# Attention and the expert stage of a two-layer block in one program, with the first chunk's head of the expert stage inside the last attention unit

**Profile.** The page is one execution under the profiler, slowest core; times in us unless marked ns, Lnnn a source line. Parts: engine busy times, 40 slices in busy tenths (PEclk is TensorE's granted clock), DMA queues, the critical chain, the costliest instruction groups (busy, mean ns, idle before and its releaser), DMA issues. The chain is left out here.

```text
span 2683.0 us, 36351 instructions
## 1 busy us (share of the span) xinstructions
PE 2459.2 (92%) x13932; PEld 1486.0 (55%) x13932; DVE 902.8 (34%) x2007; ACT 1500.9 (56%) x2169; POOL 411.5 (15%) x443
## 2 busy tenths in 40 slices
PE   5989399996968888999999999999986999999999
PEld 3767288884546642222222222222225888888888
DVE  3656322224747872211311121021004333344332
ACT  0323022222536677999999999999982322322321
POOL 0144400005524430000100100010001000000000
PEclk7999599997989988999999999999997999999999
DMA  4952366663202243111311230010004000000000
GB/s 167 430 200 85 139 239 233 234 208 88 62 29 102 99 137 96 47 43 49 93 55 43 65 84 21 17 46 23 5 7 174 24 21 4 24 24 24 24 8 9
DMA packets 109760, 233.78 MB, mean 87 GB/s; under 512 B 17268, under 2 KB 55412, under 8 KB 106756
## 3 DMA queue, kind: packets, MB, share of 16 engines
q1 hardware_dynamic: 103444, 214.68, 23.8%
q0 software_dynamic: 6144, 16.79, 2.0%
HBM read 133.89 MB, written 97.58 MB: 86 GB/s over the span
## 5 line engine op out<-in xcount | busy, mean ns | idle before, releaser
L1640 ACT ACTIVATE pq_prob<-pq_ps 128x1024 f32<-128x1024 f32 (+3 forms) x1152 | 986.4, 1135 | 35.9 <-PE pq_ps L1485 29.9
L1503 PE MATMUL pq_ps<-pq_prob,s_vx 128*17 128x512 f32 (+3 forms) x4608 | 569.7, 566 | 11.2 <-POOL pq_prob L1354 8.3
L1485 PEld LDWEIGHTS pq_ps<-pq_qst,pq_kst 50*128 50x128 f32 x2304 | 208.5, 184 | 578.9 <-ACT pq_prob L1640 529.2
L1485 PE MATMUL pq_ps<-pq_qst,pq_kst 50*128 50x512 f32 (+3 forms) x2304 | 493.6, 467 | 24.4 <-ACT pq_prob L1640 13.3
L1354 POOL TENSOR_SCALAR_AFFINE_SELECT pq_prob<-pq_prob 128x512 f32<-128x512 f32 x128 | 85.5, 669 | 899.9 <-ACT pq_prob L1640 899.9
L1768 DVE COPY pq_o_sb<-pq_ps 128x512 f32<-128x512 f32 x32 | 22.0, 686 | 536.3 <-PE pq_ps L1503 535.9
L1774 DVE RECIPROCAL pq_out_n<-pq_den 128x512 f32<-128x512 f32 x32 | 107.3, 3352 | 282.1 <-DMA pq_den<-den 282.1
L1503 PEld LDWEIGHTS pq_ps<-pq_prob,s_vx 128*17 128x17 f32 x4608 | 76.6, 95 | 157.6 <-issue 126.5
L762 ACT ACTIVATE ex_hid<-ex_u,ex_w 128x256 f32<-128x256 f32 x78 | 32.7, 470 | 216.6 <-PE ex_u L723 216.6
L2076 ACT ACTIVATE f_ha<-f_up 128x512 f32<-128x512 f32 x96 | 57.4, 598 | 169.7 <-PE f_up L2002 169.7
L723 PE MATMUL ex_u<-ex_xT,ex_w 128*128 128x256 f32 x624 | 142.9, 383 | 0.0
(11 more groups left out here) (323 smaller groups left out, 3621.3 us busy)
## 6 DMA issues: line engine op xcount, KB each, us to landing
xs<-l_zeros SPq DMA_DIRECT2D x16, 2176.0 KB, 48.7
ex_w<-w2s SPq DMA_DIRECT2D x39, 640.0 KB, 5.8
ex_w<-in_w SPq DMA_DIRECT2D x39, 514.0 KB, 3.9
ex_xt<-xs SPq DMA_DIRECT2D x39, 256.0 KB, 2.8
xs<-ex_y SPq DMA_DIRECT2D x39, 256.0 KB, 2.4
kT<-pq_turned SPq DMA_DIRECT2D x8, 1024.0 KB, 4.3
qT<-pq_turned SPq DMA_DIRECT2D x8, 1024.0 KB, 4.1
pq_kst<-kT SPq DMA_DIRECT2D x64, 128.0 KB, 2.8
```

The costliest lines, as they stand in the source:

```text
L1485: last = nc.tensor.matmul(ps[:, 2 * pair_of[m] + a, q0:], kst[g % 2][64 * a:64 * a + 50, pair, kc * CH + j * P:kc * CH + (j + 1) * P], qst ...
L1503: last = nc.tensor.matmul(ps[32 * h:32 * h + VW, 6 + u % 2, q0:], vx[:, kc, j, (g * GH + h) * VW:(g * GH + h + 1) * VW], prob[:, n % RING, ...
L1640: nc.scalar.activation(prob[:, n % RING, 2 * pair:2 * pair + 2, q0:], ps[:, 2 * pair_of[m]:2 * pair_of[m] + 2, q0:], ACT.Exp).then_inc(exp ...
```

**Old kernel.**

| what | value |
|---|---|
| time, median of 3 (lowest to highest) | 2685.06 us (2678.47 to 2685.94) |
| time of the profiled execution, its span | 2684.72 us, 2683.0 us |
| granted TensorE clock, mean | 0.959 of full speed |
| TensorE (PE) busy | 2459.2 us, 92% |
| ScalarE (ACT) busy | 1500.9 us, 56% |
| VectorE (DVE) busy | 902.8 us, 34% |
| GpSimd (POOL) busy | 411.5 us, 15% |

**Task.**

```python
def _L1_ffn_ref(x, ...):            # HEADS = 16, HD = 16, M = 64, E = 4, K = 2
    h = _rms(x, n1_w)
    q = _rms(heads(wq), qn_w); k = _rms(heads(wk), kn_w); v = heads(wv)
    scores = jnp.where(causal, q @ k.T * HD ** (-0.5), -jnp.inf)
    ao = (softmax(scores) @ v) @ wo.T
    ao = ao.at[:, :, :M].set(0.0)
    x = x + ao
    xf = _rms(x, n2_w)
    probs = softmax(nan_to_num(xf @ gate_w.T)); topv, topi = top_k(probs, K)
    wts = zeros.at[topi].add(topv / topv.sum)
    o0 = _gelu(xf @ e0_up.T) @ e0_down.T
    o1 = silu(xf @ e1_w1.T) * (xf @ e1_w2.T) @ e1_down.T
    o2 = _gelu(_gelu(_gelu(xf @ e2_l1.T) @ e2_l2.T) @ e2_l3.T) @ e2_l4.T
    o3 = _gelu(_gelu(xf @ e3_down.T) @ e3_up.T) @ e3_out.T
    moe = sum of wts[:, e] * o_e, with columns below M set to 0
    return x + moe
...
x = x + gb * _L1_ffn_ref(h, ...)
```

**Change tried.**

`project_attend` and `ffn1` become one program, `project_attend_ffn`, with the barrier and the clearing of semaphores between them gone and the expert stage's tiles laid over those of attention. The output projection and the transposes of chunk 0 are issued by TensorE behind blocks 10, 12, 18 and 20 of the last unit, and VectorE makes the norm's sums and the row split there. The loads of oT and of the down weights for chunk 0 move to the fifth unit from the end; wrest overlaps the values (vx), so its loads wait for the last values matmul. The last unit's sums are divided after the gate of chunk 0, and VectorE waits for their store before the second hidden split. The queries of unit 3 (`load_q(QRING)`) are loaded earlier, ahead of the last chunk's stores. The arithmetic of the stages in `ffn1` stays as it was, apart from the renamed tiles.

```diff
...
-def project_attend(nc, d, s):
+def project_attend_ffn(nc, d, s):
...
+    EARLY = first[UNITS - 1]
+    OUT0, OUT1, TURN0, TURN1 = EARLY + 10, EARLY + 12, EARLY + 18, EARLY + 20
...
+        base_at = nc.sbuf_base - VX_BYTES
+        wrest = fsb("wrest", [P, 2, (PIECES - HELD) * PIECE], base_at, F32R)
+        after_w = base_at + 2 * (PIECES - HELD) * PIECE * 4
+        plain = {"ha": fsb("ha", [P, HT, CH], after_w), "hb": fsb("hb", [P, HT, CH], after_w + 8192), "hc": fsb("hc", [P, HT, CH], qst_at)}
+        pA = fsb("pA", [P, 2, HT, CH], after_w + 16384, F32R)
+        pB = fsb("pB", [P, 2, HT, CH], after_w + 32768, F32R)
...
+        f_x3 = fsb("x3", [P, TILES, D], qst_at + 8192)
+        f_oT = fsb("oT", [P, KH, CH], kst0_at)
+        f_xh = fsb("xh", [P, TILES, D], kst0_at + 4096)
+        f_hT = fsb("hT", [P, KH, CH], kst0_at + 8192)
+        pT = fsb("pT", [P, 2, KH, CH], kst0_at + 12288, F32R)
+        downs = fsb("downs", [P, E1, HT, KEEP], kst0_at + 20480)
...
+                sp.wait_ge(s_done, 2 * after[0])
+                sp.wait_ge(q_stored, 16 * (QRING + 1))
+                sp.wait_ge(s_stored, 64 * (QRING + 1))
+                load_q(QRING)
                 sp.wait_ge(kt_dve, GROUPS)
                 sp.dma_start(qkT[1][LAST], turned[:, 1]).then_inc(k_stored, 16)
...
-                sp.wait_ge(s_done, 2 * after[0])
-                load_q(QRING)
                 set_ones(1)
...
+                    if u == UNITS - 1:
+                        sp.wait_ge(w_stored, 16 * (PIECES - HELD))
+                        sp.wait_ge(pv_done, N)
+                        load_weights(REST[0])
                     if u + QRING < UNITS:
                         sp.wait_ge(s_done, 2 * after[u])
                         load_q(u + QRING)
...
                     spread_sums(u)
+                    if u == UNITS - 1:
+                        sp.dma_start(f_x3[:], x3_d[0]).then_inc(x3_loaded, 16)
+                        for name in REST[1:]:
+                            load_weights(name)
                     store_out(u)
+                    if u == UNITS - 5:
+                        sp.wait_ge(s_done, 2 * first[UNITS - NC])
+                        sp.dma_start(downs[:], d["downs"]).then_inc(downs_loaded, 16)
+                        sp.wait_ge(o_stored, 64 * (UNITS - NC + 2))
+                        sp.dma_start(f_oT[:], oT_d[0]).then_inc(f_oT_loaded, 16)
                     if u <= PIECES:
                         store_piece(u - 1)
-                sp.wait_ge(o_stored, 64 * UNITS)
-                sp.wait_ge(w_stored, 16 * (PIECES - HELD))
-                sp.wait_ge(late_loaded, 64)
+                for c in range(NC):
+                    if c + 1 < NC:
+                        sp.wait_ge(a_done, 2 * c + 2)
+                        sp.wait_ge(o_stored, 64 * (UNITS - NC + c + 2))
+                        sp.dma_start(f_oT[:], oT_d[c + 1]).then_inc(f_oT_loaded, 16)
+                        sp.wait_ge(x3_added, c + 1)
+                        sp.dma_start(f_x3[:], x3_d[c + 1]).then_inc(x3_loaded, 16)
+                    sp.wait_ge(added, (c + 1) * E1 * 2)
+                    sp.dma_start(out_d[c], X[:, c]).then_inc(stored, 16)
+                sp.wait_ge(stored, NC * 16)
...
+                g.wait_ge(st_read, NC)
+                g.memset(probs[:], -1.0).then_inc(f_const_set, 1)
+                g.wait_ge(f_const_set, 1)
+                for c in range(NC):
+                    g.wait_ge(f_ssq_ready, c + 1)
+                    nc.gpsimd.tensor_scalar(f_rms[:], f_ssq[:], 1.0 / D, RMS_EPS, ALU.mult, ALU.add).then_inc(pool_seq, 1)
+                    g.wait_ge(pool_seq, c * 2 + 1)
+                    nc.gpsimd.tensor_tensor(f_rms[:], f_rms[:], halfneg[:], ALU.pow).then_inc(f_rms_ready, 1)
+                    if c == 0:
+                        g.wait_ge(downs_loaded, 16)
+                        nc.gpsimd.tensor_tensor(downs[:].rearrange("p e k n -> p (e k) n"), downs[:].rearrange("p e k n -> p (e k) n"),
+                                                s["gb1"][:, MASKED:].unsqueeze(1).to_broadcast([P, E1 * HT, KEEP]), ALU.mult).then_inc(f_const_set, 1)
+                    g.wait_ge(xhat_ready, c + 1)
+                    nc.gpsimd.tensor_tensor(X[:, c], X[:, c], s["gb1"][:].unsqueeze(1).to_broadcast([P, TILES, D]), ALU.mult).then_inc(pool_seq, 1)
+                    g.wait_ge(pool_seq, c * 2 + 2)
+                    g.wait_ge(x3_loaded, c * 16 + 16)
+                    nc.gpsimd.tensor_tensor(X[:, c], X[:, c], f_x3[:], ALU.add).then_inc(x3_added, 1)
 
             @block.tensor
             def _(pe):
@@ -1531,6 +1649,99 @@
                         turn_shift(LAST - 1)
                     elif n == ST7:
                         turn_shift(LAST)
+                    elif n in (OUT0, OUT1):
+                        half = int(n == OUT1)
+                        pe.wait_ge(o_read, UNITS - 1)
+                        pe.wait_ge(f_oT_loaded, 16)
+                        pe.wait_ge(late_loaded, 64)
+                        if half:
+                            pe.wait_ge(a_added, 1)
+                        for t in (2 * half, 2 * half + 1):
+                            for k in range(KH):
+                                last = nc.tensor.matmul(tp[0][:, (t % 2) * KEEP:(t % 2 + 1) * KEEP], f_oT[:, k, t * P:(t + 1) * P], wo[:, k, :],
+                                                        start=k == 0, stop=k == KH - 1)
+                        last.then_inc(a_done, 1)
+                    elif n in (TURN0, TURN1):
+                        h = int(n == TURN1)
+                        pe.wait_ge(xhat_ready, 1)
+                        pe.wait_ge(a_added, 2)
+                        if h:
+                            pe.wait_ge(f_hT_act, 1)
+                        for t in range(TILES):
+                            last = nc.tensor.transpose(tp[0][:, t * P:(t + 1) * P], f_xh[:, t, h * P:(h + 1) * P], s["ident"][:])
...
+                def attn_out(c):
+                    pe.wait_ge(f_oT_loaded, 16 * c + 16)
+                    pe.wait_ge(f_hT_dve, c)
+                    pe.wait_ge(log_copied, c)
+                    pe.wait_ge(o_read, UNITS)
...
-    nc.clear_and_free_semaphores(handles)
-    nc.all_engine_barrier()
-
-
-RMS_EPS = 1.1920929e-07
-
-
...
-                sp.dma_start(oT[:], oT_d[0]).then_inc(oT_loaded, 16)
-                sp.dma_start(x3[:], x3_d[0]).then_inc(x3_loaded, 16)
-                load_weights("e2_l2")
-                sp.dma_start(downs[:], d["downs"]).then_inc(downs_loaded, 16)
-                for name in REST[1:]:
-                    load_weights(name)
...
-                attn_out(0)
-                transposes(0)
...
-                squares(0)
-                turn(0)
...
-                v.wait_ge(const_set, 2)
+                for half in range(2):
+                    v.wait_ge(a_done, half + 1)
+                    x = X[:, 0, 2 * half:2 * half + 2, MASKED:]
+                    nc.vector.tensor_tensor(x, x, tp[0][:, 0:2 * KEEP].rearrange("p (t n) -> p t n", t=2), ALU.add).then_inc(a_added, 1)
+                v.wait_ge(a_added, 2)
+                v.wait_ge(s_done, 2 * first[UNITS - NC])
+                nc.vector.tensor_tensor(f_xh[:], X[:, 0], X[:, 0], ALU.mult).then_inc(squared, 1)
+                v.wait_ge(squared, 1)
+                v.wait_ge(st_read, NC)
+                nc.vector.tensor_reduce(f_ssq[:], f_xh[:], AX, ALU.add).then_inc(f_ssq_ready, 1)
+                scale(0)
+                v.wait_ge(f_trans_done, 1)
+                nc.vector.tensor_scalar(f_hT[:, 0, :], tp[0], f_nw[:, 1, 0:1], None, ALU.mult).then_inc(f_hT_act, 1)
+                v.wait_ge(f_trans_done, 2)
+                nc.vector.tensor_scalar(f_hT[:, 1, :], tp[0], f_nw[:, 1, 1:2], None, ALU.mult).then_inc(f_hT_dve, 1)
+                split_rows(0)
                 STEPS = 12
-                add_attn(0)
-                scale(0)
-                turn(0)
-                split_rows(0)
+                v.wait_ge(f_const_set, 1)
+                take_sums(UNITS - 1)
                 for c in range(NC):
                     seq = Tally(c * STEPS)
...
                             lambda: split_hidden(c, stages[0]))
                     v.wait_ge(we_ready, c + 1)
+                    if c == 0:
+                        divide(UNITS - 1)
                     v.wait_ge(x3_added, c + 1)
                     dn = 0
                     for st in stages:
+                        if c == 0 and st[0] == "e2_l2":
+                            v.wait_ge(o_stored, 64 * UNITS)
                         if st[0] in ("e2_l2", "e3_down"):
...
-                project_attend(nc, d, s)
+                project_attend_ffn(nc, d, s)
         lin.close()
         mods.close()
-        late = ExitStack()
-        keep(late, "fence", [P, LATE_BYTES // 4], side="right")
-        if upto > 6:
-            ffn1(nc, d, s)
-        late.close()
...
```

(96 more changed lines are left out.)

296 lines of the change are left out of this document (84 added, 212 removed).

**After the run.** The edit saved 1.8% of the run time.

| | before | after |
|---|---|---|
| median (lowest to highest) | 2683.07 us (2678.47 to 2685.94) | 2634.95 us (2628.40 to 2635.15) |
| profiled execution, its span | 2684.72 us, 2683.0 us | 2628.40 us, 2626.7 us |
| granted TensorE clock, mean | 0.959 | 0.968 |
| PE busy | 2459.2 us, 92% | 2439.3 us, 93% |

The ratio is 0.9819, 95% interval 0.9805 to 0.9833: 48 us less. The two profiled executions differ by more, 56.3 us. Part of that is ahead of the code that changed: attention's first score matmul starts at 977.6 us before and at 973.4 after, and over the traces of this study that start lies anywhere from 972.8 to 980.6, though the change alters no instruction ahead of it. So stretches are compared from that start on.

The account below looks back on a forecast made before the run. ScalarE, with TensorE nearly as busy, was taken to fill attention's units, a serial chain to bound the seam. Gross 52.3 us, less 6.2 given back and 4 of stall, nets 42: 2643 us, likely 2632 to 2656.

Parts of the forecast that it names:

- the emptied seam: Between attention and experts: the serial chain leaves the path, expert matmuls starting right behind the last values matmul; 42.2 us go.
- The idle seam: From last sums read (2005.8) to unbroken expert matmuls (2048.0): 42.2 us go, the gate's at most 2.6 us staying.
- The queries of unit 3: At attention's start: loading these queries earlier should take away TensorE's 7.4 us wait in unit 3.
- The clock behind the seam: First expert matmuls: without idling, some 14 run at 0.24 instead of 0.43 us, saving 2.7 us.
- The head inside the last unit: In the full last unit: output projection (2.6 us) and eight transposes (about 1 us) are given back.
- The stall behind the last unit's store: In the expert stage, about 35 us after the seam: VectorE's split waits for the store behind bulk weights; 4 us allowed.
- the rate: Weight loading after attention: 2.1 MB take 9 us at 232 GB/s, the remaining 5.8 MB up to 25 us more.
- e2_l3: Expert stage about 35 us after the seam, into which weight loading and the store wait were to reach; 4 us stall.

**Why the prediction was right, and where its terms were off.**

The prediction was faster by 42 us, to 2643 us, with 2632 to 2656 as the range. The kernel took 2634.95 us, 48 us less. Direction and range held, and so did the main mechanism, the emptied seam; four terms of the sum were off, and one was missing. The misses went both ways, so the nearness of the total owes something to luck.

The main cause of the gain is the seam between attention and the experts. Before, the last sums were read at 2005.8 us and unbroken expert matmuls began at 2048.0; after, 1997.6 and 1999.6. From the last sums to the gate of chunk 1 the traces show 121.9 us before and 81.2 after, 40.7 of the 52.1 us between the two traces from the first score matmul on. With the head of chunk 0 put back behind the last unit, in the same merged program, that stretch took 102.6 us and the last unit 56.4 instead of 62.5: hiding the head is worth 21.4 us at the seam and costs 6.1 in the unit, 15.3 net (10.5 by the medians of the two kernels, whose first part, ahead of attention, scatters by several us). The other 19.3 us of the seam are the last sums' trip through memory, the barrier and the first loads, which ran beside nothing before and run beside attention or the held weights' matmuls now, and with them about 0.9 us of the tiles' new starts, told below. How these 19.3 us split was not tried.

- **The idle seam, 42.2 us.** Right: 40.2 us went, the 2.0 us left being the gate's small matmuls, which the prediction had counted at 2.6 at most.

- **The queries of unit 3, 7.4 us.** The mechanism is right, the size too small. With the load put back late, the kernel took 2640.74 us, 5.8 more, and in the traces all units but the last together took 9.9 us more. The idle time itself is 7.3 us; the rest goes with a lower clock, a granted 0.93 instead of 0.98 from 1000 to 1100 us, which was not tried apart. The step that failed is taking a wait of TensorE at its own length. What the prediction did at the seam, counting the slow matmuls behind an idle stretch, was missing here.

- **The clock behind the seam, 2.7 us saved.** Wrong in the changed kernel's trace. The first 13 or so expert matmuls still run at 0.43 us each, the granted clock being 0.53 of full speed in their 7 us, near the lower of its two levels, 1.2 GHz. The step that failed is "without idling these 2.7 us are saved too": TensorE does not idle any more, but it runs the gate's 16 matmuls of 4 columns behind attention's last blocks, and the clock falls. With the gate moved into the last unit the expert matmuls started at 0.24 us, and the last unit slowed down instead; that kernel took 2636.23 us, no less than the changed one. The fall is not certain. In three more runs with the gate at the seam it held only the first 6 to 8 matmuls, and in one, which moved nothing but the held weights by 32 bytes, it did not come. There the seam was 1.3 us shorter and not 2.7, because TensorE then waited 1.5 us for the oT of chunk 1. What makes the fall come or stay away is open.

- **The head inside the last unit, 3.6 us.** Too small, 6.1 measured (the last unit takes 62.5 us with the head, 56.4 without). TensorE's own added work was sized about right, 2.6 us by the run with GpSimd's multiply moved away. The other 3.5 are a chain that the prediction did not look at: GpSimd's multiply of the down weights ran 6.75 us beside VectorE's scaling, which took 7.62 us instead of 1.14, 6.84 of them in the first of its four instructions. TensorE waited 1.91 us for it, and its clock fell. In one run the same wait came without the fall and the unit took 61.0 us, so about 1.9 of the 3.5 are the wait and 1.5 the clock. With the multiply moved the unit took 59.1 us and the kernel 2630.75. The trace of before had the same sign, VectorE's cast of the rows, 0.43 us alone, beside the same multiply:

```profile
2035.02 6.67 POOL L1958 TENSOR_TENSOR f_downs<-f_downs,s_gb 128x3072 f32<-128x3072 f32 x1 [1.93 <-DMA f_downs<-in_downs]
...
2036.99 4.98 DVE L2101 CAST f_pT<-f_hT 128x512 fp32r<-128x512 f32 x1
```

The Trainium skill agrees: "GPSIMD Engine Reference", section Specifications, has GpSimd's SBUF interfaces shared with VectorE, with contention for VectorE's instructions in a 2-port mode or with two inputs in SBUF. The trace shows the contention, 6.84 us beside 6.75; which of the two cases the scaling and the cast are, no run here shows.

- **The stall behind the last unit's store, 4 us.** It did not come: TensorE waits for nothing from the last values matmul to the end. The step that failed is mainly the rate. The prediction took the 232 GB/s of the window from 2000 to 2050 us, a mean that holds idle time of the queues. While they load the weights move at 382 GB/s, and the last store, for which VectorE waits 8.8 us, has landed at 2028.1 us, 30.5 us after the last sums. e2_l3 begins at 2035.1, 37.5 us after them. The margin is thin, though, at a place that the prediction did not name: the oT of chunk 1 is loaded behind the last store and lands less than 1 us ahead of TensorE's need. In four other runs in which TensorE came there sooner, it waited 0.4 to 3.5 us for it, 3.5 with the gate moved into the last unit.

- **What was missing: 8 us from where tiles lie.** From the gate of chunk 1 to the end the kernel took 555.3 us before and 547.9 after, at full granted clock and with TensorE never waiting in either. A chunk takes 79.21 us before and 78.15 after, by the stores of the output, first before, then after:

```profile
2128.66 0.38 SPq L1943 DMA_DIRECT2D out_dram<-s_xres  x1
...
2207.87 0.38 SPq L1943 DMA_DIRECT2D out_dram<-s_xres  x1
```

```profile
2157.89 0.38 SPq L1408 DMA_DIRECT2D out_dram<-s_xres  x1
...
2236.04 0.38 SPq L1408 DMA_DIRECT2D out_dram<-s_xres  x1
```

The merged program lays pT, pA and pB at starts that are multiples of 64 bytes within a partition; before they began 32 bytes past one. An expert matmul with weights from wrest went from 234.3 to 226.7 ns. With pA and pB alone moved by 32 bytes, those that read them went back to 233 ns, those that read pT stayed near 228, chunks 1 to 7 lost 5.7 us of the 7.4, and the kernel took 2640.63 us. The step that failed is one that the prediction never wrote down: it took the time of the unchanged matmuls as given.

From 42 us forecast to 52.1 between the traces: the queries and what went with them in the units before the last gave 2.7 more (10.1), the seam's idle time less the gate 0.6 more, the clock 2.7 less, the last unit 2.5 less, the store 4 more, and the tiles 7.4 in chunks 1 to 7 and about 0.9 in chunk 0. That is 5.2 us one way and 15.6 the other, and leaves 0.3 over. Between the 52.1 and the 48 of the medians lies the scatter ahead of attention.

**What to carry to other kernels.**

At a seam between two stages, read the idle time between the last full instruction of one and the first full one of the next, and put the next stage's serial head under the first stage's work, with no large GpSimd operation beside VectorE's links of it. Ask of every wait, and of narrow matmuls put into or behind attention's blocks, what clock the matmuls behind them get, and look in more than one trace, as the answer here differed between runs with the same instructions at that place. Before a term is counted as saved, look for what TensorE waits for next. When tiles are laid out anew, compare the pitch of unchanged matmuls before and after, since 32 bytes in the start of a moving tile were worth 3% of each.

**What the runs showed of the hardware that was not expected.**

- A 128x512 fp32r matmul, back to back at full granted clock, took 226.7 ns from start to start where both moving tile and weights began at a multiple of 64 bytes in the partition, and 233 to 234 ns where the moving tile began 32 bytes off it. With weights in the held tile it took 235.8 ns with the moving tile at a multiple of 64 and 230.8 ns with it 32 bytes off; moving the held weights themselves by 32 bytes changed it by 1.0 ns only. So the start of the moving tile is shown to matter, and a rule for the weights is not found. All the tiles at a multiple of 64 but the moved held weights were at a multiple of 128 too, so the two are not told apart.

The Trainium skill, "TensorE: Matmul & The Clock Gate", section "Wait — 56ns, not 53.3ns?", has 215.7 ns from start to start for 512 columns at full clock. It is below all of these; here the measured ones decide, and none of these matmuls is a bare one, as each comes with a weight load of its own.

- 16 matmuls of 4 columns, 2.35 us, behind attention's last blocks had the 13 or so matmuls behind them at 0.43 us instead of 0.24, without idle time between them; moved into attention they did the same there (eight values matmuls took 1.73 us instead of 1.05). In three more runs it was 6 to 8 matmuls, in one none, and between expert matmuls the same 16 (gates of chunks 1 to 7) left the granted clock at 1.00 in every trace.

- GpSimd's tensor_tensor over 128x3072 fp32 made VectorE's four tensor_scalar of 128x256 take 7.62 us instead of 1.14, the first of the four taking 6.84 us, about as long as GpSimd's 6.75, and the others 0.34 each.
